# Single high and low steps on TensorE, and normalisation of three groups on GpSimd by (multiply, add)

## The chip, the cores and the metric

The kernel runs on the 8 cores of one Trainium2 chip. Every core runs the same program on its own part of the data and no core waits for another. The time is that of the slowest core, in microseconds (us). Each core has five engines with an instruction queue each, worked off in order: TensorE (PE, with its weight loads PEld), VectorE (DVE), ScalarE (ACT), GpSimd (POOL) and SyncE (SP, which only issues DMAs here). Only semaphores order one engine against another.

## The reference

Three residual blocks follow each other on x of shape (4, 1024, 128), all in float32:

```
x = x + 0.5 * ffn(layernorm(x))          # 128 -> 512 -> 512 -> 128, weights +1 or -1, relu between
x = x + attention(layernorm(x))          # one head of 128; scores q k^T are not scaled
x = x + 0.5 * ffn(layernorm(x))          # the same ffn weights

theta = 0.5 + 0.2 * sigmoid(qk) + 0.15 * tanh(qk) + 0.1 * relu(qk)
attention = (softmax(theta) @ v) @ Wo.T + bo
```

## The kernel before, in words

**Tiling.** Core 2b + h has the 512 queries of half h of batch entry b. It computes the first ffn and the keys and values for all 1024 tokens of that entry (its own half first), and the scores, the attention and the second ffn for its own 512. Tokens go in tiles of 128 and in groups of two tiles (PAIR, 256 tokens): groups 0 and 1 are its own half and 2 and 3 the other one in the first ffn; groups 4 and 5 are its own tokens again in the second ffn.

**High and low parts.** Most matrix products take their operands in a narrower float32 form. To keep the precision, an operand is split: ScalarE writes a rounded high part out of PSUM (`x_high`, `h1_high`, `h2_high`, `key_high`, `query_high`), and VectorE subtracts it from the full value to give the low part (`x_low`, `h1_low` and so on). TensorE then multiplies the weights with both and adds the two in PSUM. A score block takes three such products (high by high, high by low, low by high) of 512 columns.

**Stages.** First ffn: transposes of x, `layer_0` (8 matmuls of 256 columns a group), `layer_1` (32), `layer_2` (8), transposes back, the residual on VectorE. Then the layernorm of the attention: `statistics` and `aggregate` on VectorE give the mean and the variance, `reciprocal_std` on GpSimd (an add and a power, L360 and L363) gives 1/std, and `normalise` (L694) on VectorE writes `xn`, two tiles of 128x128 a group. TensorE transposes `xn` (`transpose_keys`, L1057), ScalarE and VectorE write the keys' high and low parts and the full keys (`key_full`) for the values. Then queries, scores, and for each of 8 score blocks (half h of the keys, query tile j): `relu_max` (L709), `shift_add` (L714) and `add_full` (L719) on VectorE, `tanh_half`, `tanh_full` (L444, L448) and `exps` (L452) on ScalarE, `transpose_theta` (L1080) and `attend` (L1085) on TensorE. Last the second ffn and two stores.

**What sets the order.** Every engine's order is written out by hand, call by call. The tables at the head (`STATISTICS`, `SCORES`, ...) repeat that order, and `nth` turns a place in a table into the semaphore value to wait for. PSUM has eight banks; the tables `..._BANK` say which block of results lies in which bank, so a bank's next user waits for the readers of the one before it. `tanh_h`, `tanh_f` and `p_t` hold four score blocks at a time, `key_f` and `ffn_t` two groups.

**The start.** 24 matmuls on zeros run on TensorE while the first DMAs are under way. Then come the transposes of the first two tiles, the first weights (`centred_weights`, L994, which ScalarE and VectorE write out for half of the columns each), three more matmuls on zeros, the transposes of group 1, and `layer_0`.

Of the kernel before, what the change touches and what calls it, by code (L numbers as in the profile page):

```python
# [17 lines left out]
START, STOP, DONE = 1, 2, 4  # L18
# [3 lines left out]
CENTRED = [1, 0]  # L22
LAYER_0 = [(0, 0), (0, 1), (1, 0), (1, 1), (3, 1), (3, 0), (2, 1), (2, 0), (4, 1), (4, 0), (5, 1), (5, 0)]
LAYER_1 = [(0, 0), (0, 1), (1, 0), (1, 1), (3, 1), (3, 0), (2, 0), (2, 1), (4, 1), (4, 0), (5, 0), (5, 1)]
# [3 lines left out]
VALUES = [(1, 1), (0, 1), (0, 0), (1, 0), (3, 1), (3, 0), (2, 0), (2, 1)]  # L28
QUERIES = [0, 1]
SCORES = [(0, 0), (0, 1), (0, 2), (0, 3), (1, 0), (1, 2), (1, 1), (1, 3)]  # L30
THETA_TRANSPOSES = [(0, 0), (0, 1), (0, 2), (1, 0), (1, 1), (1, 2), (0, 3), (1, 3)]
ATTENDS = [(0, 0), (0, 1), (0, 2), (1, 0), (1, 1), (1, 2), (0, 3), (1, 3)]
X_TILE_TRANSPOSES = [(4, 1), (4, 0), (5, 0), (5, 1)]
LAYER_2_BY_TOKEN = [(5, 0), (5, 1)]
X_HIGH = [0, 1, 3, 2, 4, 5]
FIRST_ACT = [0]
H1_HIGH = [(0, 0), (0, 1), (1, 0), (1, 1), (3, 1), (3, 0), (2, 1), (2, 0), (4, 1), (4, 0), (5, 1), (5, 0)]
H2_HIGH = [(0, 0), (0, 1), (1, 0), (1, 1), (3, 1), (3, 0), (2, 0), (2, 1), (4, 1), (4, 0), (5, 0), (5, 1)]
# [4 lines left out]
VALUE_OUT = [1, 0, 2, 3]  # L43
TANH_HALF = [(0, 0), (0, 1), (0, 2), (0, 3), (1, 0), (1, 1), (1, 2), (1, 3)]
TANH_FULL = [(0, 1), (0, 0), (0, 2), (0, 3), (1, 0), (1, 1), (1, 2), (1, 3)]
EXPS = [(0, 0), (0, 1), (0, 2), (1, 0), (1, 1), (1, 2), (0, 3), (1, 3)]
RESCALES = [1, 0, 2, 3]
SAVES = [0, 1, 2, 3]
STATISTICS = [(0, 0), (3, 0), (2, 0), (1, 0), (0, 1), (1, 1), (3, 1), (2, 1), (5, 2), (4, 2)]
AGGREGATES = [(0, 0), (2, 0), (3, 0), (1, 0), (0, 1), (1, 1), (3, 1), (2, 1), (4, 2), (5, 2)]  # L50
X_LOW = [0, 1, 3, 2, 4, 5]
FIRST_DVE = [1]
MIDDLE_DVE = [1, 0, 3, 2]
H1_LOW = [(0, 0), (0, 1), (1, 0), (1, 1), (3, 1), (3, 0), (2, 1), (2, 0), (4, 1), (4, 0), (5, 1), (5, 0)]
H2_LOW = [(0, 0), (0, 1), (1, 0), (3, 1), (1, 1), (3, 0), (2, 0), (2, 1), (4, 0), (4, 1), (5, 0), (5, 1)]
RESIDUALS = [0, 1, 3, 2, 4]
NORMALISED_DVE = [0, 1, 3, 2]
KEY_LOW = [0, 1, 3, 2]
QUERY_LOW = [0, 1]
RELU_MAX = [(0, 0), (0, 1), (0, 2), (0, 3), (1, 0), (1, 1), (1, 2), (1, 3)]  # L60
SHIFT_ADD = [(0, 0), (0, 1), (0, 2), (1, 0), (1, 1), (1, 2), (0, 3), (1, 3)]
THETA = [(0, 1), (0, 0), (0, 2), (1, 0), (1, 1), (1, 2), (0, 3), (1, 3)]
MAXIMUM_STEPS = [1, 0, 2, 3]
DENOMINATORS = [0, 1, 2, 3]
JOINS = [0, 1, 2, 3]
RECIPROCALS = [0, 1, 2, 3]
X2 = [0, 1, 2, 3]
RESIDUAL_TILES = [(5, 0), (5, 1)]
TOKEN_FACTORS = [0, 3, 2, 1, 4, 5]
RECIPROCAL_STDS = [0, 1, 3, 2]  # L70
ATTENTION = [(0, 0), (0, 1), (0, 2), (0, 3), (1, 0), (1, 1), (1, 2), (1, 3)]


W0_BANK, S_BANK = (4, 6), 5
WO_BANK, W_QUERY_BANK, W_VAL_BANK = 7, 0, 3
X_BANK = (0, 1, 4, 1, 6, 7)
Z1_BANK = ((0, 5), (3, 6), (6, 1), (1, 5), (4, 0), (2, 3))
Z2_BANK = ((0, 7), (5, 2), (1, 4), (3, 4), (1, 0), (5, 3))
Y_BANK = (0, 5, 5, 6, 2, None)
Y_TILE_BANK = (6, 7)  # L80
FFN_T_BANK = (7, 3, 0, 7, 4, None)
KEY_BANK = (6, 2, 0, 5)
VALUE_BANK = (3, 4, 3, 4)
QUERY_BANK = (7, 6)
SCORE_BANK = ((1, 7, 6, 2), (5, 2, 7, 0))
THETA_BANK = ((3, 1, 4, 6), (4, 4, 5, 7))
ATT_BANK = ((6, 3, 2, 4), (1, 3, 2, 6))
# [7 lines left out]
def macaron_kernel(nc, x, w, b, bo, k0, k1, k2, s, out):  # L95
# [19 lines left out]
    with ExitStack() as ctx:  # L115
# [3 lines left out]
        def sem(name):  # L119
# [29 lines left out]
        ffn_t = sb("ffn_t", [P, 2, PAIR])  # L149
# [3 lines left out]
        rstd = sb("rstd", [P, 2, 2 * NJ])  # L153
        token_scale = sb("token_scale", [P, 3, 2, 2 * NJ])
# [7 lines left out]
        key_f = sb("key_f", [P, 2, PAIR])  # L162
# [41 lines left out]
        z1_ps = sem("z1_ps")  # L204
# [18 lines left out]
        queries_ps = sem("queries_ps")  # L223
        query_high_done = sem("query_high_done")
        query_low_done = sem("query_low_done")
        scores_ps = sem("scores_ps")
# [16 lines left out]
        normalised_dve = sem("normalised_dve")  # L243
        first_weights_act = sem("first_weights_act")
        z2_ps = sem("z2_ps")
# [6 lines left out]
            sem("const_step"), sem("mag_step"), sem("factor_step"), sem("rstd_step"))  # L252
        out_done = sem("out_done")
# [61 lines left out]
        def _(pool):  # L315
# [57 lines left out]
            token_factor(0)  # L373
            pool.wait_ge(k2_in, 16)
            last_weights()
            pool.wait_ge(aggregates_done, nth(AGGREGATES, 3, 0))
            token_factor(3)
            token_factor(2)
# [3 lines left out]
            reciprocal_std(0)  # L382
            pool.wait_ge(aggregates_done, nth(AGGREGATES, 1, 1))
            reciprocal_std(1)
            pool.wait_ge(aggregates_done, nth(AGGREGATES, 3, 1))
            reciprocal_std(3)
            pool.wait_ge(aggregates_done, nth(AGGREGATES, 2, 1))
            reciprocal_std(2)
            pool.wait_ge(aggregates_done, nth(AGGREGATES, 4, 2))
# [5 lines left out]
        def _(act):  # L395
# [36 lines left out]
            def key_full(g):  # L432
                nc.scalar.activation(key_f[:, g % 2, :], key_ps(g), ACT.Identity, bias=1.0).then_inc(key_full_done, 1)
# [906 lines left out]
```

## Time and profile before

| what | value |
|---|---|
| three runs | 72.78, 72.86 and 73.55 us, median 72.86 |
| the profiled execution | 72.81 us, its slowest core's span 70.8 us |
| spans of the eight cores | 69.8 to 70.8 us |
| PE busy | 65.0 us (92%), 506 instructions |
| PEld, weight loads | 61.1 us (86%), 506 |
| DVE busy | 54.3 us (77%), 164 |
| ACT busy | 38.1 us (54%), 85 |
| POOL busy | 14.0 us (20%), 43 |
| the chain of waits, by engine | PE 71%, DVE 22%, ACT 2%, issue 1% |

A matmul's row starts where TensorE takes it up and ends where its last result is written; the next one starts long before that. So a busy PE need not be at full rate: the distance between starts tells the rate. Everything here is from the slowest core of the profiled execution; the 2.0 us between its span and its time lie before the first and after the last instruction.

### The profile page before, as it was taken

Reading aid. Unit: us, or ns where it says so; the run is one execution under the profiler, and the core shown is the slowest. Engines: PE = TensorE matmul, PEld = TensorE weight load, DVE = VectorE, ACT = ScalarE, POOL = GpSimd, SP = SyncE. Lnnn points to the kernel's source line nnn. Section 1 sums busy time; section 2 is a strip of 40 time slices with the busy share of each in tenths; the row PEclk is TensorE's granted clock in tenths of the full one; section 3 lists DMA queues with packets and bytes.
Section 4 is the critical chain, followed back from the end, with each engine's and each line's share of the span. In section 5 each row is a group of like instructions: output and inputs, shape, how many; then the busy total and the mean of one; then the engine's idle time right before and its main releaser. Section 6 shows DMA issues by size and latency. Waiting matters only on the chain.

```text
span 70.8 us, 1365 instructions; the slowest of 8 cores (69.8 to 70.8 us)
## 1 busy us (share of the span) xinstructions
PE 65.0 (92%) x506; PEld 61.1 (86%) x506; DVE 54.3 (77%) x164; ACT 38.1 (54%) x85; POOL 14.0 (20%) x43
## 2 busy tenths in 40 slices
PE   4999999999999999979996597999999999999950
PEld 4967999999999999969984485999998999999940
DVE  1068989981846978998999999999899694781660
ACT  0724537334439622387769957997565802924400
POOL 5302850007542005450040000000000000192000
PEclk9999999999999999999999999999999999999997
DMA  0798400000000000000000000000000000000003
GB/s 1 208 157 246 128 0 0 9 0 0 0 0 0 0 0 14 0 0 0 0 5 0 0 0 0 0 0 9 0 0 0 0 0 0 0 9 0 0 16 133
DMA packets 2248, 1.66 MB, mean 23 GB/s; under 512 B 322, under 2 KB 2114, under 8 KB 2242
## 3 DMA queue, kind: packets, MB, share of 16 engines
q1 hardware_dynamic: 1826, 1.31, 7.4%
q10 hardware_dynamic: 416, 0.26, 1.2%
q8 instruction: 4, 0.07, 0.4%
q14 instruction: 2, 0.02, 0.1%
HBM read 1.31 MB, written 0.26 MB: 22 GB/s over the span
## 4 chain that ended last, share of the span: by engine, by line
PE 71%; DVE 22%; ACT 2%; issue 1%
PE bank L1022 27%; PE bank L1085 11%; PE bank L1013 9%; PE bank L1032 5%; DVE terms L709 4%; PE bank L1091 4%; PE bank L1080 4%; DVE x_sb L671 4%; PE bank L983 3%; DVE terms L714 3%; DVE stats L684 3%; DVE xn L694 2%; DVE terms L719 2%; PE bank L1066 2%; PE bank L994 1%; PE bank L1042 1%
## 5 line engine op out<-in xcount | busy, mean ns | idle before, releaser
L1022 PE MATMUL bank<-h,w 128*128 128x256 f32 x192 | 25.1, 281 | 0.0
L1022 PEld LDWEIGHTS bank<-h,w 128*128 128x128 f32 x192 | 23.3, 188 | 0.2 <-DVE h L660 0.2
L660 DVE SCALAR_TENSOR_TENSOR h<-bank,h 128x512 fp32r<-128x512 f32 x24 | 15.9, 685 | 7.7 <-ACT h L416 7.5
L416 ACT ACTIVATE h<-bank 128x512 fp32r<-128x512 f32 x24 | 14.0, 598 | 13.2 <-PE bank L1022 6.8
L1085 PE MATMUL bank<-value,p_t 128*128 128x130 f32 x64 | 8.6, 276 | 0.4 <-ACT p_t L452 0.4
L1085 PEld LDWEIGHTS bank<-value,p_t 128*128 128x128 f32 x64 | 7.9, 191 | 0.7 <-ACT p_t L452 0.6
L1013 PE MATMUL bank<-xn_t,w 128*128 128x256 f32 x48 | 8.1, 311 | 0.0
L348 POOL TENSOR_TENSOR token_scale<-mean_var,eps_mhalf 128x2 f32<-128x2 f32 x6 | 1.3, 222 | 33.2 <-DVE mean_var L689 33.1
L1013 PEld LDWEIGHTS bank<-xn_t,w 128*128 128x128 f32 x48 | 7.1, 218 | 0.3 <-ACT w L400 0.2
L1066 PE MATMUL bank<-key_t,query_t 128*128 128x512 f32 x24 | 6.6, 411 | 0.4 <-DVE key_t L699 0.4
L684 DVE BATCH_NORM_STATS2 stats<-x_sb 128x6 f32<-128x128 f32 x20 | 4.7, 282 | 2.7 <-DMA x_sb<-x_dram 2.6
L1032 PE MATMUL bank<-h,w 128*128 128x256 f32 x40 | 6.2, 287 | 0.0
L714 DVE SCALAR_TENSOR_TENSOR terms<-terms,row_max,tanh_h 128x512 f32<-128x512 f32 x8 | 5.9, 746 | 0.0
L448 ACT ACTIVATE tanh_f<-bank 128x512 f32<-128x512 f32 x8 | 5.0, 623 | 1.1 <-DVE terms L709 1.1
L452 ACT ACTIVATE p_t<-bank 128x512 f32<-128x512 f32 x8 | 4.9, 610 | 1.1 <-PE bank L1080 1.1
L719 DVE SCALAR_TENSOR_TENSOR terms<-tanh_f,terms 128x512 f32<-128x512 f32 x8 | 5.5, 686 | 0.0
L1066 PEld LDWEIGHTS bank<-key_t,query_t 128*128 128x128 f32 x24 | 4.2, 188 | 1.3 <-DVE key_t L699 0.6
L1032 PEld LDWEIGHTS bank<-h,w 128*128 128x128 f32 x40 | 5.2, 189 | 0.0
L444 ACT ACTIVATE tanh_h<-bank 128x512 f32<-128x512 f32 x8 | 4.8, 616 | 0.6 <-DVE terms L709 0.6
L411 ACT ACTIVATE xn_t<-bank 128x256 fp32r<-128x256 f32 x6 | 2.3, 380 | 4.8 <-PE bank L983 4.8
L1080 PE MATMUL bank<-ident,terms 128*128 128x128 f32 x32 | 4.7, 276 | 0.0
L351 POOL TENSOR_TENSOR token_scale<-token_scale,eps_mhalf 128x2 f32<-128x2 f32 x6 | 4.3, 725 | 0.5
(83 smaller groups left out, 85.0 us busy)
## 6 DMA issues: line engine op xcount, KB each, us to landing
k_u<-k_dram ACTq DMA_DIRECT2D x2, 128.0 KB, 3.6
x_sb<-x_dram SPq DMA_DIRECT2D x2, 128.0 KB, 3.3
x_sb<-x_dram SPq DMA_DIRECT2D x1, 256.0 KB, 5.3
w_raw<-w_dram SPq DMA_DIRECT2D x1, 256.0 KB, 5.6
out_dram<-x_sb SPq DMA_DIRECT2D x2, 128.0 KB, 1.7
k_u<-k_dram SPq DMA_DIRECT2D x1, 128.0 KB, 4.4
k_u<-k_dram SPq DMA_DIRECT2D x1, 64.0 KB, 5.0
bo_wide<-bo_dram SPq DMA_DIRECT2D x1, 64.0 KB, 4.7
```

The costliest lines, as they stand in the source:

```text
L416: nc.scalar.activation(out_ap, z, ACT.Relu).then_inc(done, 1)
L448: nc.scalar.activation(tanh_f[:, place(h, j) % 4, :], score_ps(h, j), ACT.Tanh).then_inc(tanh_full_done, 1)
L660: nc.vector.scalar_tensor_tensor(out_ap, z, 0.0, high.bitcast(F32), ALU.max, ALU.subtract).then_inc(done, 1)
L684: last = nc.vector.bn_stats(stats[:, ln, j, :], x_sb[:, j, :])
L714: nc.vector.scalar_tensor_tensor(terms[:, h, j, :], terms[:, h, j, :], row_max[:, h, j:j + 1], tanh_h[:, place(h, j) % 4, :], ALU.subtract ...
L719: nc.vector.scalar_tensor_tensor(terms[:, h, j, :], tanh_f[:, place(h, j) % 4, :], K_TANH / (K_SIGMOID / 2), terms[:, h, j, :], ALU.mult, ...
L1013: last = nc.tensor.matmul(bank[Z1_BANK[g][p]][:, i * PAIR:(i + 1) * PAIR], w0[:, 2 * p + i, :], xn_t[:, slot(g), part, :], start=(part == ...
L1022: last = nc.tensor.matmul(z, w1[:, t, i, :], h1[:, slot(g), part, t, :], start=(part == HI and bool(at & START)), stop=(part == LO and boo ...
L1032: last = nc.tensor.matmul(bank[Y_BANK[g]][:, 0:PAIR], w2[:, t, :], h2[:, slot(g), part, t, :], start=(part == HI and bool(at & START)), st ...
L1066: last = nc.tensor.matmul(out_ap, lhs(a), rhs(c), start=(n == 0), stop=(n == 2))
L1080: last = nc.tensor.transpose(theta_ps(h, j)[:, cols], terms[:, h, j, cols], ident[:])
L1085: last = nc.tensor.matmul(att_ps(h, j), p_t[:, place(h, j) % 4, t * P:(t + 1) * P], value[:, h * NJ + t, :], start=(t == 0), stop=(t == NJ ...
```

## The change

**Steps.** On TensorE the functions `layer_0`, `layer_1`, `layer_2`, `layer_2_by_token`, `queries` and `scores` no longer take a high and a low part together. Each step is now one part alone (two matmuls, or one for queries and scores), so that the steps on high parts can be placed before the low part exists. The matmuls are the same ones and as many; their order is new.

**Normalisation.** `normalise` of groups 0, 1 and 2 is taken from VectorE and given to GpSimd, behind `reciprocal_std` of the same group, as x * rstd + (-mean * rstd). The shift takes two more small instructions for a group. Group 3 stays on VectorE.

**Order and room.** The orders on all engines and the tables of banks are new. `tanh_h`, `tanh_f` and `p_t` now hold all eight score blocks, `key_f` four groups and `ffn_t` five. The transposes of group 1 of x stand behind the first `layer_0` and the first step of `layer_1`.

```diff
-NORMALISED_DVE = [0, 1, 3, 2]
+NORMALISED_DVE = [3]
+NORMALISED_POOL = [0, 1, 2]
...
-SCORES = [(0, 0), (0, 1), (0, 2), (0, 3), (1, 0), (1, 2), (1, 1), (1, 3)]
+SCORES = [(0, 0), (0, 1), (0, 2), (0, 3), (1, 2), (1, 3), (1, 0), (1, 1)]
...
-        tanh_h = sb("tanh_h", [P, 4, CH])
-        tanh_f = sb("tanh_f", [P, 4, CH])
-        p_t = sb("p_t", [P, 4, CH])
+        tanh_h = sb("tanh_h", [P, 2, NJ, CH])
+        tanh_f = sb("tanh_f", [P, 2, NJ, CH])
+        p_t = sb("p_t", [P, 2, NJ, CH])
...
+            def normalise(g):
+                n = unit(g)
+                k = NORMALISED_POOL.index(g)
+                nc.gpsimd.tensor_tensor(shift[:, 0, n], mean_var[:, 1, n, 0], rstd[:, 1, n],
+                                        ALU.mult).then_inc(shift_step, 1)
+                pool.wait_ge(shift_step, 2 * k + 1)
+                nc.gpsimd.tensor_scalar(shift[:, 1, n], shift[:, 0, n], -1.0, None, ALU.mult).then_inc(shift_step, 1)
+                pool.wait_ge(shift_step, 2 * k + 2)
+                for j in TILES[g]:
+                    last = nc.gpsimd.tensor_scalar(xn[:, j, :], x_sb[:, j, :], rstd[:, 1, j:j + 1],
+                                                   shift[:, 1, j:j + 1], ALU.mult, ALU.add)
+                last.then_inc(normalised_pool, 1)
...
+            def run_steps(steps, products, done):
+
+                for *what, at in steps:
+                    made = list(products(*what))
+                    for n, (out_ap, lhs, rhs) in enumerate(made):
+                        last = nc.tensor.matmul(out_ap, lhs, rhs, start=(n == 0 and bool(at & START)),
+                                                stop=(n == len(made) - 1 and bool(at & DONE)),
+                                                skip_group_check=True)
+                    if at & DONE:
+                        last.then_inc(done, 1)
...
             def layer_1(g, steps):
-                for i, t, *flags in steps:
-                    at = flags[0] if flags else 0
-                    z = bank[Z2_BANK[g][i // 2]][:, i % 2 * PAIR:(i % 2 + 1) * PAIR]
-                    for part in (HI, LO):
-                        last = nc.tensor.matmul(z, w1[:, t, i, :], h1[:, slot(g), part, t, :],
-                                                start=(part == HI and bool(at & START)),
-                                                stop=(part == LO and bool(at & STOP)))
-                    if at & DONE:
-                        last.then_inc(z2_ps, 1)
+                def products(p, t, part):
+                    for i, z in enumerate(halves(Z2_BANK[g][p])):
+                        yield z, w1[:, t, 2 * p + i, :], h1[:, slot(g), part, t, :]
+                run_steps(steps, products, z2_ps)
...
+            pe.wait_ge(first_weights_act, nth(FIRST_ACT, 0))
+            layer_0(0, [(0, 0, START)])
+            pe.wait_ge(x_low_done, nth(X_LOW, 0))
+            layer_0(0, [(0, 1, DONE)])
+            pe.wait_ge(first_weights_dve, nth(FIRST_DVE, 1))
+            layer_0(0, [(1, 0, START), (1, 1, DONE)])
+            pe.wait_ge(h1_high_done, nth(H1_HIGH, 0, 0))
+            pe.wait_ge(middle_dve, nth(MIDDLE_DVE, 1))
+            layer_1(0, [(1, 1, 0, START)])
             pe.wait_ge(x_in[1], 16)
             transpose_pair(1)
...
+            scores(0, 3, [(1, 0, 0), (0, 0, DONE)])
+            pe.wait_ge(normalised_pool, nth(NORMALISED_POOL, 2))
+            transpose_keys(2)
+            pe.wait_ge(tanh_full_done, nth(TANH_FULL, 0, 1))
+            values(3, 0)
+            values(1, 1)
+            pe.wait_ge(key_high_done, nth(KEY_HIGH, 2))
+            scores(1, 0, [(1, 0, START), (0, 0, 0)])
```

On GpSimd, the difference at the place where 1/std of groups 3 and then 2 is computed (L360 and L363), with the token factor of group 2 (L348 to L354, needed by its residual), the shift (L369, L372) and the two tiles (L375):

```order
 L360 TENSOR_TENSOR rstd<-mean_var,eps_mhalf 128x2 [waits aggregates_done]
 L363 TENSOR_TENSOR rstd<-rstd,eps_mhalf 128x2 [waits rstd_step]
+L348 TENSOR_TENSOR token_scale<-mean_var,eps_mhalf 128x2
+L351 TENSOR_TENSOR token_scale<-token_scale,eps_mhalf 128x2 [waits factor_step]
+L354 TENSOR_SCALAR token_scale<-token_scale,ffn_scale 128x2 [waits factor_step]
 L360 TENSOR_TENSOR rstd<-mean_var,eps_mhalf 128x2 [waits aggregates_done]
 L363 TENSOR_TENSOR rstd<-rstd,eps_mhalf 128x2 [waits rstd_step]
+L369 TENSOR_TENSOR shift<-mean_var,rstd 128x2 [waits reciprocal_stds]
+L372 TENSOR_SCALAR shift<-shift 128x2 [waits shift_step]
+L375 TENSOR_SCALAR xn<-x_sb,rstd,shift 128x128 [waits shift_step]
+L375 TENSOR_SCALAR xn<-x_sb,rstd,shift 128x128
```

Four instructions were added behind the power of group 2 (and of groups 0 and 1, further up), each waiting for the one before it but the last; the token factor of group 2 has moved here from a place further up.

On TensorE, before, from the last scores of half 0 (key_t, query_t) over the transposes of xn for group 2 (L1057) to the first attend (L1085):

```order
L1066 MATMUL bank<-key_t,query_t 128x512 x5
L1057 MATMUL bank<-ident,xn 128x128 [waits normalised_dve]
L1057 MATMUL bank<-ident,xn 128x128
L1061 MATMUL bank<-w_val,key_f 128x128
L1061 MATMUL bank<-w_val,key_f 128x128 [waits key_full_done]
L1061 MATMUL bank<-w_val,key_f 128x128
L1066 MATMUL bank<-key_t,query_t 128x512 [waits key_low_done]
L1066 MATMUL bank<-key_t,query_t 128x512 x5
L1066 MATMUL bank<-key_t,query_t 128x512 [waits tanh_full_done]
L1066 MATMUL bank<-key_t,query_t 128x512 x2
L1080 MATMUL bank<-ident,terms 128x128 [waits theta_done]
L1080 MATMUL bank<-ident,terms 128x128 x7
```

The same place in the changed kernel (the transposes of xn are L1075, values L1079, scores L1034, transposes of theta L1095):

```order
L1034 MATMUL bank<-key_t,query_t 128x512 x2
L1075 MATMUL bank<-ident,xn 128x128 [waits normalised_pool]
L1075 MATMUL bank<-ident,xn 128x128
L1079 MATMUL bank<-w_val,key_f 128x128 [waits tanh_full_done]
L1079 MATMUL bank<-w_val,key_f 128x128
L1034 MATMUL bank<-key_t,query_t 128x512 [waits key_high_done]
L1034 MATMUL bank<-key_t,query_t 128x512 x3
L1095 MATMUL bank<-ident,terms 128x128 [waits theta_done]
L1095 MATMUL bank<-ident,terms 128x128 x3
L1034 MATMUL bank<-key_t,query_t 128x512 [waits tanh_half_done]
L1079 MATMUL bank<-w_val,key_f 128x128
L1034 MATMUL bank<-key_t,query_t 128x512
```

The transposes of xn now wait for GpSimd; the scores of half 1 wait for the high part of the keys first and for the low part only later, and the first transposes of theta stand between them.

## Rows read from the trace of the kernel before

**Rows 1.** Windows: start to end, length; busy us (x instructions) of each engine; PEclk, DMA.

```profile
30.20:34.50 4.30, 3.87 (x34) 3.59 (x32) 4.10 (x16) 3.11 (x10) 0.90 (x2) 1.00 0.00 0
34.50:44.02 9.52, 7.71 (x42) 6.05 (x40) 9.52 (x27) 7.69 (x19) 0.88 (x2) 1.00 0.00 1
44.02:56.50 12.48, 12.47 (x103) 11.79 (x103) 11.51 (x34) 9.89 (x25) 0.00 (x0) 1.00 0.01 1
```

**Rows 2.** Waits of all engines: us in total, times, longest; those of TensorE.

```profile
PE bank L1061 <- ACT key_f L433: 1.0, 1, 1.0
...
PE bank L1057 <- DVE xn L694: 0.4, 1, 0.4
...
PE bank L1085 <- ACT p_t L452: 0.4, 1, 0.4
PE bank L1066 <- DVE key_t L699: 0.4, 1, 0.4
```

**Rows 3.** The chain of waits in order of time: start, us, what.

```profile
14.54 1.81 PE bank L1022 x16
...
44.02 1.16 PE bank L1085 x8
...
45.62 0.69 PE bank L1066 x3
...
47.77 0.90 PE bank L1085 x8
48.66 0.45 PE bank L1080 x4
...
53.94 0.60 PE bank L1080 x4
...
56.57 1.61 PE bank L1022 x12
```

**Rows 4.** Timeline of the start: start, us, engine, line, operation; idle before it.

```profile
4.82 1.03 PE L994 MATMUL bank<-k_u,centre 128*128 128x256 fp8e4 x4
...
5.89 0.47 ACT L400 ACTIVATE w<-bank,half_sign 128x256 fp32r<-128x256 f32 x1 [1.10 <-PE bank L994]
5.97 0.63 PE L983 MATMUL bank<-ident,x_sb 128*128 128x128 f32 x2
6.42 3.13 PE L1013 MATMUL bank<-xn_t,w 128*128 128x256 f32 x16
```

**Rows 5.** Groups of instructions on GpSimd: busy us, mean ns of one.

```profile
L354 POOL TENSOR_SCALAR token_scale<-token_scale,ffn_scale 128x2 f32<-128x2 f32 x6 | 1.7, 291 | 0.6
...
L367 POOL TENSOR_SCALAR w<-k_u 128x512 fp32r<-128x512 uint8 x1 | 0.6, 626 | 0.0
```

**Rows 6.** Timeline of GpSimd and VectorE around 8 and around 28.5 us.

```profile
7.40 0.87 DVE L629 TENSOR_SCALAR w<-k_u,half_sign 128x512 fp32r<-128x512 uint8 x2
...
8.00 0.83 POOL L351 TENSOR_TENSOR token_scale<-token_scale,eps_mhalf 128x2 f32<-128x2 f32 x1
...
28.29 0.25 DVE L689 BATCH_NORM_AGGREGATE mean_var<-stats 128x2 f32<-128x6 f32 x2
...
28.61 0.19 POOL L360 TENSOR_TENSOR rstd<-mean_var,eps_mhalf 128x2 f32<-128x2 f32 x1 [0.66 <-DVE mean_var L689]
...
28.89 0.69 POOL L363 TENSOR_TENSOR rstd<-rstd,eps_mhalf 128x2 f32<-128x2 f32 x1
28.94 0.59 DVE L694 TENSOR_SCALAR xn<-x_sb,mean_var,rstd 128x128 f32<-128x128 f32 x2
```

**Rows 7.** Timeline of the attention: two in a row on ScalarE and VectorE, a hand-over.

```profile
43.86 1.09 ACT L444 ACTIVATE tanh_h<-bank 128x512 f32<-128x512 f32 x2
...
44.87 1.41 DVE L714 SCALAR_TENSOR_TENSOR terms<-terms,row_max,tanh_h 128x512 f32<-128x512 f32 x2
...
47.60 1.06 PE L1085 MATMUL bank<-value,p_t 128*128 128x130 f32 x8
47.80 0.60 ACT L452 ACTIVATE p_t<-bank 128x512 f32<-128x512 f32 x1
```

More of the change, by code:

```diff
@@ L1008, in fold_value @@
                 nc.tensor.matmul(bank[W_VAL_BANK][:, 0:D], w_bias[:, 2, :], wo_t[:], start=True, stop=True).then_inc(w_val_ps, 1)
-            def layer_0(g, p):
-                for i in range(2):
-                    for part in (HI, LO):
-                        last = nc.tensor.matmul(bank[Z1_BANK[g][p]][:, i * PAIR:(i + 1) * PAIR], w0[:, 2 * p + i, :],
-                                                xn_t[:, slot(g), part, :], start=(part == HI), stop=(part == LO))
-                last.then_inc(z1_ps, 1)
@@ L1028, in layer_2 @@
-            def layer_2(g, steps):
-                for t, *flags in steps:
-                    at = flags[0] if flags else 0
-                    for part in (HI, LO):
-                        last = nc.tensor.matmul(bank[Y_BANK[g]][:, 0:PAIR], w2[:, t, :], h2[:, slot(g), part, t, :],
-                                                start=(part == HI and bool(at & START)),
-                                                stop=(part == LO and bool(at & STOP)))
-                    if at & DONE:
-                        last.then_inc(y_ps, 1)
@@ L1038, in layer_2_by_token @@
-            def layer_2_by_token(g, i, steps):
-                for t, *flags in steps:
-                    at = flags[0] if flags else 0
-                    for part in (HI, LO):
-                        last = nc.tensor.matmul(bank[Y_TILE_BANK[i]][:, 0:D],
-                                                h2[:, slot(g), part, t, i * P:(i + 1) * P], w2[:, t, :],
-                                                start=(part == HI and bool(at & START)),
-                                                stop=(part == LO and bool(at & STOP)))
-                    if at & DONE:
-                        last.then_inc(y_tile_ps, 1)
+            def run_steps(steps, products, done):
[7 more added lines that the diff above has]
+                        last.then_inc(done, 1)
@@ new lines, in halves, with layer_0, products @@
+            def halves(bank_no):
+                return [bank[bank_no][:, i * PAIR:(i + 1) * PAIR] for i in range(2)]
+            def layer_0(g, steps):
+                def products(p, part):
+                    for i, z in enumerate(halves(Z1_BANK[g][p])):
+                        yield z, w0[:, 2 * p + i, :], xn_t[:, slot(g), part, :]
+                run_steps(steps, products, z1_ps)
+            def layer_1(g, steps):
+                def products(p, t, part):
+                    for i, z in enumerate(halves(Z2_BANK[g][p])):
+                        yield z, w1[:, t, 2 * p + i, :], h1[:, slot(g), part, t, :]
+                run_steps(steps, products, z2_ps)
@@ new lines, in _ @@
+            layer_1(1, [(0, 2, 1, 0)])
+            layer_0(3, [(1, 1, DONE)])
+            layer_1(1, [(1, 3, 1, START)])
+            layer_1(0, [(0, 2, 0, DONE)])
+            pe.wait_ge(h1_low_done, nth(H1_LOW, 3, 0))
+            layer_1(3, [(1, 0, 0, START)])
+            layer_1(0, [(1, 3, 0, DONE)])
+            layer_1(1, [(1, 3, 0, 0), (0, 1, 1, 0)])
+            layer_1(3, [(1, 1, 0, 0)])
+            pe.wait_ge(h1_high_done, nth(H1_HIGH, 3, 1))
+            layer_1(3, [(1, 2, 0, 0)])
@@ new lines, in _ @@
+            layer_1(1, [(1, 2, 1, 0)])
+            pe.wait_ge(h1_low_done, nth(H1_LOW, 3, 1))
+            layer_1(3, [(0, 3, 1, START)])
+            layer_0(2, [(0, 1, DONE)])
+            layer_1(3, [(1, 1, 1, 0)])
+            layer_1(1, [(1, 1, 1, 0), (1, 1, 0, 0), (1, 0, 1, 0)])
+            layer_1(3, [(0, 1, 1, 0)])
+            layer_1(1, [(0, 0, 0, 0)])
+            layer_1(3, [(0, 0, 0, 0)])
+            layer_1(1, [(0, 0, 1, 0), (1, 0, 0, 0)])
+            layer_1(3, [(1, 2, 1, 0)])
@@ L1160, in _ @@
[L1160 to L1172 removed]
+            layer_2(0, [(1, 1, 0), (0, 0, DONE)])
```

910 lines of the change are left out of this document (476 added, 434 removed).

## The prediction, made before the change was run

> **What bounds it now.** I read the windows first, then the waits, then the chain in order of time. In the windows the reader is to see where TensorE has room: from 30.20 to 34.50 us it is busy 3.87 of 4.30 us, from 34.50 to 44.02 us 7.71 of 9.52, behind that 12.47 of 12.48 [rows 1]. So the two middle windows hold 2.24 us of idle time. The waits name them: 0.4 us for `xn` of group 1 from VectorE, 1.0 us for the full keys of group 2 from ScalarE, 0.4 us for their low part, 0.4 us for the first exponentials, 2.2 us together [rows 2]. VectorE is busy 9.52 of 9.52 us there [rows 1], so these waits end when its queue gets there. Outside that stretch a microsecond is gained only where TensorE's queue runs with smaller hitches. Its rates come from the chain: 16 matmuls of 256 columns in 1.81 us (0.113 each), three of 512 in 0.69 (0.23), an `attend` of eight in 0.90, four transposes in 0.45 [rows 3]. The chain's pieces behind 44 us that took longer than these rates are its hitches: 1.16 us for eight, 0.60 for four, 1.61 for twelve (at 0.113: 1.36), 0.26, 0.16 and 0.25 too much [rows 3].
>
> The profiled execution took 72.81 us, 0.05 under the median of the runs; the sum is made against it.
>
> **The change, part by part.** The matmuls are the same and as many, so only waits can change. I follow the new order on each engine with the durations of the rows: TensorE at the rates above; two equal 512-column instructions on ScalarE in 1.09 us, so the second starts 0.49 behind the first; on VectorE 0.66 [rows 7]; 0.20 us from the moment TensorE could start the next matmul to the start of the reader (47.60 and 47.80) [rows 7].
>
> *Start.* ScalarE's half of the first weights is now built first, so it needs two of the four matmuls that take 1.03 us, and `layer_0` can start about 0.4 us before 6.42 [rows 4]. The transposes of group 1 stood in the shadow of that wait, at 5.97 [rows 4]; now they stand behind `layer_0` and cost 0.43 there (the next starts at 6.42). `layer_1` now waits for the first `h1_high`, about 0.1. Two more changes from transposes to matmuls with split operands cost some 0.09 each, an estimate: the piece of twelve that took 0.25 too much [rows 3] begins with one and holds a short wait besides. Net 0.2 us later at the end of `layer_1` of group 2: 30.45 us, where the old order, with the same work done, stands at 30.28. In between I find no wait that VectorE or ScalarE does not meet in time.
>
> *GpSimd.* What is added to a group's chain: shift, negation and two tiles. The add takes 0.19, the power 0.69, each starts 0.08 behind its forerunner [rows 6]; the shift I price as the add (0.19), the negation as the two-element multiply (0.29) [rows 5]. No row shows a 128x128 multiply and add on GpSimd. From below it is bound by the two-element multiply with a scalar from memory, 0.29, from above by the 512-element one, 0.63 [rows 5]. I take 0.40: 0.29 and 128 of the 512 elements' share of the difference, rounded up. It is nearest to the lower row, having a quarter of the elements of the upper. Two tiles, the second overlapping by 0.05, make 0.75. From the end of `aggregate` to `xn`: 0.08 + 0.19 + 0.08 + 0.70 + 0.09 + 0.19 + 0.08 + 0.29 + 0.09 + 0.75 = 2.5 us. On VectorE the two tiles took 0.59 [rows 6]; taking three groups off frees 1.5 us there at 0.51 each (28.94 to the next instruction), but only VectorE's queue gains that.
>
> Group 0 has room: its aggregate ends near 24.6, `xn` at 27.1, TensorE comes at 27.6. Group 1: aggregate 28.26, `xn` 30.79, TensorE at 30.68, a wait of 0.15. Group 2 decides. Its aggregate now stands behind the second `relu_max`, which needs the second score block (TensorE done at 35.2, 0.24 for the reader, 0.69 for itself); the aggregate ends at 36.35 and `xn` at 38.9. TensorE has finished the scores of half 0 at 37.13. **It waits 1.8 us**, with the values and all scores of half 1 behind it. The old kernel came to those transposes without waiting.
>
> *What goes.* Behind them, the high part of the keys is enough for the first scores of half 1: a wait of 0.2 at 39.8, in place of the 1.0 and 0.4 us. The wait for the first exponentials goes, since two transposes and half a score block lie between. An idle TensorE costs more than its idle time, since its pipeline drains: the eight of an `attend` last 1.06 us from first start to last end [rows 7], but the next starts 0.90 behind the first [rows 3], so 0.16 each time. The four old waits cost 2.2 + 4 x 0.16 = 2.85 us; the new ones, counted from where the next could have started, 0.15 + 0.1 (for `ffn_out` of group 2) + 1.8 + 0.2 = 2.25. Gain 0.6. Three more changes between kinds of matmul cost 0.25.
>
> So the first `attend` starts at 44.22, not 44.02, but with one block of theta (0.44) transposed already: 0.25 us ahead, which is 0.2 - 0.6 + 0.25 = -0.15 by the terms and 0.25 by the walk; I take -0.2.
>
> *From there to the end.* The old hitches of 0.26, 0.16, 0.25 and three more of the kind, 0.11 to 0.14 each, make 1.04 us. In the new order ScalarE runs without a break from 43.4 to about 53.5 and VectorE nearly so; TensorE meets them within 0.1 us at each block, and waits 0.2 and 0.07 for the last two tiles of x; with five changes of kind that is 0.7. Gain 0.35. The second ffn and the stores have the same work and, by the same walk, no wait.
>
> **Sum:** -0.2 - 0.35 = -0.55: 72.81 - 0.55 = 72.26, so **72.2 us**.
>
> Buffers for all eight blocks cost nothing and take waits away that the above has counted; if they did not, ScalarE's tanh of half 1 would wait.
>
> **A page against the row.** GpSimd's first power took 0.83 us, and the later one 0.69, and at that time VectorE ran two 512-element instructions from SBUF [rows 6]; it was also the first of its kind, so the row does not tell which. The Trainium skill, GPSIMD Engine Reference, section 1 Specifications, says that GpSimd shares its SBUF interfaces with VectorE and contends with VectorE instructions that have two SBUF inputs. `shift_add` is such a one and runs beside `normalise` of group 2. The introduction of the same page calls VectorE about twice as fast at ordinary elementwise work; by that the two tiles would take about 1.02 us, an estimate, in place of 0.75, and the sum would be 0.5 us worse.
>
> **Rivals.**
> *Slower, by GpSimd.* Groups 1 and 2 lie on the path one to one, since TensorE waits for both. At 0.63 a tile the pair takes 1.21, so 0.46 more a group and 0.9 in all; 20% more on the rest of the chain (as 0.83 to 0.69) 0.35 a group, 0.7 in all: 72.2 + 1.6 = 73.8. It decides from 2.8 us between aggregate and `xn` on (0.3 more a group eats the gain). For it: the 0.83, and tiles of 128x128 have no row. Against: 1/std on GpSimd took 0.19 and 0.69 beside busy VectorE queues later [rows 6].
>
> *No gain, by ScalarE.* Its 21 instructions from 43.4 to 53.5 have no slack. Its rows last 0.60 to 0.62 each, and if the distance is 0.52 and not 0.49, 0.6 us come in as waits of `attend`: 72.8. For it: before, that window left ScalarE 2.6 us idle (9.89 of 12.48 [rows 1]), and now it has nearly none. Against: the 0.49 is a row [rows 7].
>
> *More gain.* At 0.29 a tile groups 1 and 2 save 0.15 and 0.2; where the slowest core's DMA for group 1 of x comes late, `layer_0` no longer waits for it, which can give 0.3: 71.6.
>
> *That the change does not do what it says*: its orders show the tiles on GpSimd and the parts in steps of their own, so no.
>
> **Chances.** The forecast (71.9 to 72.5) 0.42, more gain 0.15, no gain 0.24, slower by GpSimd 0.19. The range of 8 in 10 reaches from the middle of the gaining rival, 71.3, to that of the slow one, 73.5. One per cent, which is about what this measurement can tell from none, lies at 72.1 and 73.5: faster 0.40, same 0.40, slower 0.20.
>
> **What would show it.** Right: `xn` of group 2 comes 2.4 to 2.6 us behind its aggregate; TensorE's longest wait, 1.6 to 2.0 us, is that of its transposes for GpSimd; the first `attend` starts near 44.2; ScalarE is busy all but 0.5 us from 43.5 to 53.5; `layer_1` of group 2 ends near 30.5. Wrong: tiles over 0.5 us on GpSimd, waits of `attend` for exponentials of more than 0.3 us together, a wait in the first ffn, or a first `layer_0` that does not start by 6.1.

## The result, and the profile after

| kernel | runs | median | lowest to highest |
|---|---|---|---|
| before | 4 | 73.20 us | 72.78 to 74.07 |
| with the change | 4 | 74.58 us | 74.14 to 75.00 |

The ratio is 1.017, with a 95% interval of 1.010 to 1.024: slower by 1.0 to 2.4%, where 72.2 us was forecast. (The medians in this document are of all executions; the ratios leave out a kernel's slow ones, those more than 1.5% above its fastest or with one die slower at a lower clock, among them one of 79.3 us in the first set of "wait filled, 27 zeros", and none is given where too few are left.) The profiled execution took 75.0 us. From its page, of core 7, the slowest: the span, the busy times, and the TensorE clock in 40 slices of the span.

```profile
span 73.2 us, 1379 instructions; the slowest of 8 cores (70.1 to 73.2 us)
...
PE 67.5 (92%) x506; PEld 64.0 (87%) x506; DVE 53.6 (73%) x158; ACT 37.8 (52%) x85; POOL 18.0 (25%) x55
...
PEclk9999999999999999999999659999999999999999
```

VectorE has 0.7 us less work and GpSimd 4.0 us more, as meant. What was not foreseen stands in the clock row: a 6 and a 5, where the old kernel's windows from 30.20 to 56.50 us have 1.00 [rows 1]. All cores of the changed kernel, with span and mean granted clock:

```profile
core 0: 70.1 us, clock 0.990
core 1: 72.3 us, clock 0.970
core 2: 70.6 us, clock 0.993
core 3: 71.9 us, clock 0.967
core 4: 70.4 us, clock 1.000
core 5: 73.2 us, clock 0.977
core 6: 71.7 us, clock 0.976
core 7: 73.2 us, clock 0.977
```

Before, the cores took 69.8 to 70.8 us at 0.994 to 1.000. Now three of eight take 70.1 to 70.6, and the five at 0.967 to 0.977 take 71.7 to 73.2. Windows of core 7 (columns as in [rows 1]) show where:

```profile
37.00:40.60 3.60, 1.52 (x11) 1.04 (x10) 3.58 (x12) 3.03 (x7) 2.54 (x6) 1.00 0.01 2
40.60:44.00 3.40, 3.40 (x13) 2.91 (x14) 3.34 (x6) 1.92 (x5) 0.00 (x0) 0.51 0.00 0
44.00:47.50 3.50, 3.50 (x27) 3.23 (x26) 2.16 (x6) 2.04 (x5) 0.00 (x0) 0.99 0.00 0
```

In the first stretch TensorE stands idle for over 2 us. In the second its clock is granted at half, the 1.2 GHz level, and it issues 13 instructions; then it is back at 2.4 GHz. The timeline of TensorE on core 7 (start, us, engine, line, operation, idle before):

```profile
37.74 0.71 PE L1034 MATMUL bank<-key_t,query_t 128*128 128x512 f32 x2
40.53 0.63 PE L1075 MATMUL bank<-ident,xn 128*128 128x128 f32 x2 [2.08 <-POOL xn L375]
40.95 1.06 PE L1079 MATMUL bank<-w_val,key_f 128*128 128x128 f32 x4
41.66 2.05 PE L1034 MATMUL bank<-key_t,query_t 128*128 128x512 f32 x4
...
46.96 0.50 PE L1100 MATMUL bank<-value,p_t 128*128 128x130 f32 x3
```

and the same steps on core 4, whose clock stayed at 1.0:

```profile
36.27 0.71 PE L1034 MATMUL bank<-key_t,query_t 128*128 128x512 f32 x2
39.08 0.44 PE L1075 MATMUL bank<-ident,xn 128*128 128x128 f32 x2 [2.10 <-POOL xn L375]
39.35 0.61 PE L1079 MATMUL bank<-w_val,key_f 128*128 128x128 f32 x4
39.99 1.20 PE L1034 MATMUL bank<-key_t,query_t 128*128 128x512 f32 x4
...
44.21 1.06 PE L1100 MATMUL bank<-value,p_t 128*128 128x130 f32 x8
```

Both cores wait alike for `xn` of group 2. From those transposes to the first `attend` core 7 needs 6.43 us and core 4 needs 5.13; over the five cores that fell it is 6.41 to 6.71. So a fall costs 1.3 to 1.6 us. The other 1.45 us between the two lie ahead: on cores 5 and 7 the clock first rose to 1.0 at 9.78 and 9.92 us, on the others by 6.54. The trace's clock records begin with this first rise, so the clock row and the mean clock count the time ahead of it as 1.0. The matmuls show that it was not; on core 7:

```profile
5.87 2.08 PE L1034 MATMUL bank<-xn_t,w 128*128 128x256 f32 x8
7.78 0.79 PE L1034 MATMUL bank<-h,w 128*128 128x256 f32 x2
```

The eight matmuls of 256 columns start 0.24 us apart (7.78 less 5.87, by eight), where the rate later is 0.113 [rows 3]. One core of the old kernel's profile has such a late rise too (core 3, at 8.64): its slowest, on which the prediction was built.

The chain on GpSimd, of group 2 on core 7, and `shift_add` of VectorE, which runs beside it:

```profile
37.59 0.20 POOL L360 TENSOR_TENSOR rstd<-mean_var,eps_mhalf 128x2 f32<-128x2 f32 x1 [3.10 <-DVE mean_var L711]
37.86 0.71 POOL L363 TENSOR_TENSOR rstd<-rstd,eps_mhalf 128x2 f32<-128x2 f32 x1
38.65 0.20 POOL L369 TENSOR_TENSOR shift<-mean_var,rstd 128x2 f32<-128x2 f32 x1
38.94 0.56 POOL L372 TENSOR_SCALAR shift<-shift 128x2 f32<-128x2 f32 x1
39.60 0.88 POOL L375 TENSOR_SCALAR xn<-x_sb,rstd,shift 128x128 f32<-128x128 f32 x2
...
38.01 1.41 DVE L736 SCALAR_TENSOR_TENSOR terms<-terms,row_max,tanh_h 128x512 f32<-128x512 f32 x2
```

This answers [rows 5] and [rows 6]: add and power as priced, a pair of tiles 0.88 for 0.75, the negation 0.56 for 0.29, and 2.98 us from the aggregate's end (37.50) to `xn`.

### The profile page after: what moved, and what is told of

It is laid out like the page before. It is cut to its first block, busy times and chain, and to the rows that moved or that the text cites. A ratio compares the mean times of both kernels' runs of the same rounds, so it can differ in the third digit from the quotient of the medians.

```text
span 73.2 us, 1379 instructions; the slowest of 8 cores (70.1 to 73.2 us)
## 1 busy us (share of the span) xinstructions
PE 67.5 (92%) x506; PEld 64.0 (87%) x506; DVE 53.6 (73%) x158; ACT 37.8 (52%) x85; POOL 18.0 (25%) x55
## 4 chain that ended last, share of the span: by engine, by line
PE 78%; DVE 9%; POOL 7%; issue 2%; ACT 1%
PE bank L1034 49%; PE bank L1100 10%; PE bank L1095 5%; PE bank L1106 4%; PE bank L1002 3%; POOL xn L375 2%; PE bank L1079 2%; DVE x_sb L693 2%; POOL rstd L363 2%; DVE terms L731 2%; PE bank L1075 1%; PE bank L1013 1%; DVE stats L706 1%; POOL shift L372 1%; PE bank L1070 1%
## 5 line engine op out<-in xcount | busy, mean ns | idle before, releaser
L1034 PE MATMUL bank<-h,w 128*128 128x256 f32 x232 | 32.9, 290 | 0.0
L1034 PEld LDWEIGHTS bank<-h,w 128*128 128x128 f32 x232 | 29.9, 194 | 0.1
L348 POOL TENSOR_TENSOR token_scale<-mean_var,eps_mhalf 128x2 f32<-128x2 f32 x6 | 1.3, 220 | 32.7 <-DVE mean_var L711 32.7
L1034 PE MATMUL bank<-xn_t,w 128*128 128x256 f32 x48 | 9.2, 315 | 0.0
L1034 PE MATMUL bank<-key_t,query_t 128*128 128x512 f32 x24 | 8.6, 468 | 0.0
L1034 PEld LDWEIGHTS bank<-xn_t,w 128*128 128x128 f32 x48 | 7.6, 214 | 0.1
L1034 PEld LDWEIGHTS bank<-key_t,query_t 128*128 128x128 f32 x24 | 4.6, 212 | 0.5
L1095 PE MATMUL bank<-ident,terms 128*128 128x128 f32 x32 | 4.8, 285 | 0.0
L1095 PEld LDWEIGHTS bank<-ident,terms 128*128 128x128 f32 x32 | 4.1, 150 | 0.4 <-issue 0.2
L1106 PE MATMUL bank<-zeros 128*128 128x128 bf16 x27 | 3.3, 313 | 1.0 <-DVE zeros L634 1.0
```

What stands on the lines that cost most here:

```text
L1034: last = nc.tensor.matmul(out_ap, lhs, rhs, start=(n == 0 and bool(at & START)), stop=(n == len(made) - 1 and bool(at & DONE)), skip_group ...
L1095: last = nc.tensor.transpose(theta_ps(h, j)[:, cols], terms[:, h, j, cols], ident[:])
L1106: nc.tensor.matmul(bank[b_][:, 0:P], zeros[:], zeros[:], start=True, stop=True)
```

## The experiments

**The theory**: the standstill makes TensorE's clock fall on part of the cores, and with eight cores, of which the slowest counts, one is nearly always hit. **The rivals**: the wait costs its own length and the clock little; or the new order of steps costs the time; or the start does. Four or five runs or more of each kernel, eight cores each; a core counts as fallen with a mean clock under 0.98 (none lies between 0.977 and 0.988). Each ratio is to the executions of the old kernel that were taken beside that kernel, for the change to the 73.20 above:

| kernel | median us | ratio to before, interval | cores fallen | median span, not fallen | slowest core, median | time outside the span |
|---|---|---|---|---|---|---|
| before, three sets | 73.76, 73.44, 73.58 | 1 | 6 of 480 | 70.5 to 70.6 | 71.4 to 71.7 | 2.0 |
| the change | 74.58 | 1.017 [1.010, 1.024] | 12 of 32 | 70.4 | 72.8 | 1.8 |
| wait filled | 73.62 | none given | 0 of 32 | 70.5 | 71.8 | 1.8 |
| (subtract, multiply) | 75.12 | 1.015 [1.005, 1.026] | 17 of 32 | 70.6 | 73.1 | 2.0 |
| group 2 on VectorE | 74.23 | 0.998 [0.992, 1.005] | 0 of 80 | 70.2 | 71.7 | 2.6 |
| all on VectorE | 74.25 | none given | 0 of 32 | 70.7 | 72.1 | 2.2 |
| before, stalled | 78.45 | 1.066 [1.054, 1.077] | 40 of 40 | none | 76.3 | 2.1 |
| (multiply, subtract) | 75.33 | 1.021 [1.007, 1.036] | 22 of 40 | 71.4 | 73.5 | 1.8 |
| 27 zeros | 74.45 | 1.017 [1.010, 1.024] | 26 of 40 | 70.3 | 72.7 | 1.8 |
| before, 27 zeros | 73.12 | 0.999 [0.996, 1.003] | 0 of 96 | 70.7 | 71.1 | 2.0 |
| wait filled, 27 zeros | 72.81 | 0.993 [0.990, 0.996] | 0 of 96 | 70.7 | 71.0 | 1.8 |
| group 2 on VectorE, 27 zeros | 73.41 | 0.999 [0.995, 1.002] | 0 of 80 | 70.4 | 70.8 | 2.6 |
| the same, GpSimd's steps kept | 72.91 | 0.995 [0.992, 0.999] | 0 of 80 | 70.4 | 70.8 | 2.1 |

The old kernel shows a fall too, on 6 of 480 cores; what brings it about there, no trace shows.

### The wait filled

```diff
+            pe.wait_ge(residual_done, nth(RESIDUALS, 2))
+            keep_warm(36, 0)
             pe.wait_ge(normalised_pool, nth(NORMALISED_POOL, 2))
             transpose_keys(2)
```

> The changed kernel with 36 matmuls of zeros on TensorE (into the bank that keys(2) overwrites next) ahead of the wait for xn of group 2. The wait itself stays: keys(2) still starts about 3.0 us after the aggregate. Theory (the granted clock falls because TensorE stands for 2.2 us, and that is most of the loss): the clock stays at 1.0 between 39 and 45 us on every core, the stretch of 3.4 us at half the clock goes, and the slowest core gets back 1.5 to 1.7 us: 72.9 us (72.6 to 73.3), ratio to before 0.99 to 1.00. Rival (the GpSimd chain alone costs the time, the clock is a side show): 74.4 to 74.7, ratio 1.015 to 1.02. Second rival (the clock falls for another reason than the standstill, such as what GpSimd or VectorE do): the half clock is still there and the time is 74.4 to 74.7.

TensorE's timeline on core 4, and the page's clock row:

```profile
36.35 0.71 PE L1034 MATMUL bank<-key_t,query_t 128*128 128x512 f32 x2
36.91 2.18 PE L1106 MATMUL bank<-zeros 128*128 128x128 bf16 x36
39.16 0.44 PE L1075 MATMUL bank<-ident,xn 128*128 128x128 f32 x2
...
PEclk9999999999999999999999999999999999999996
```

The transposes start where they did (39.16, against 39.08 on core 4 without the zeros), and no core of 32 falls. The time is 73.62 where before has 73.76 on that chip: the loss is gone. The forecast of 72.9 was 0.7 too low, since in three of four executions one core takes 71.7 to 72.2 us (in the profile core 7, with the late rise); the fourth has no such core and took 72.42. The chain on GpSimd is as long as ever and the transposes start as late, so the first rival falls: the wait's length alone does not make the kernel slower than the old one. The second falls with the clock.

### A standstill in the old kernel

```diff
             reciprocal_std(2)
+            pool.wait_ge(reciprocal_stds, nth(RECIPROCAL_STDS, 2))
+            for i in range(8):
+                last = nc.gpsimd.tensor_scalar(unused[:, i, :], x_sb[:, 4 + i % 2, :], rstd[:, 1, 4:5], rstd[:, 1, 5:6],
+                                               ALU.mult, ALU.add)
+            last.then_inc(stalled, 1)
...
+            pe.wait_ge(stalled, 1)
             transpose_keys(2)
```

> The kernel before, nothing of the change in it, with eight unused tiles of multiply and add on GpSimd behind the power of group 2, for which keys(2) waits: GpSimd is busy from 36.4 to about 39.9 us, so TensorE stands for about 2.2 us ahead of keys(2). Theory (a standstill of this length in front of keys(2) makes the granted clock fall on part of the cores, whatever brought it about): several of the eight cores show 0.5 for 3.4 us after the standstill, as 12 of 32 cores did in the changed kernel; the standstill costs up to 2.2 us itself on every core, the fall another 1.5 on those that show it: slowest core 73.5 to 74.5, time 75.5 to 76.5. Rival (the fall comes from the new order of steps): all clocks at 0.99 to 1.0, time 74.5 to 76.

The longest waits of TensorE, and the page's clock row:

```profile
PE bank L1064 <- POOL unused L393: 3.2, 1, 3.2
PE bank L1068 <- ACT key_f L440: 1.0, 1, 1.0
...
PEclk9999999999999999999999555699999999999999
```

The stall came out longer than meant, 3.2 us, since a tile of this kind took 0.55 here, and the time of 78.45 us lies above both forecasts. All 40 cores fell, four of the eight profiled ones for 6.8 us instead of 3.4. Nothing of the change is in this kernel, so the new order is not needed for a fall. Over the kernels, which differ in more than this wait, the count goes with the standstill: two waits of 0.9 and 0.6 us (group 2 on VectorE) 0 of 80 cores, 2.1 us 12 of 32 and 26 of 40, 2.4 to 2.5 us (the two kernels with a subtraction, below) 17 of 32 and 22 of 40, 3.2 us 40 of 40. The Trainium skill, TensorE: Matmul & The Clock Gate, Part 1, calls the low clock the default state, which activity lifts; the zeros agree with it, as they compute nothing that is used and hold the clock at 1.0.

### Group 2, or all groups, on VectorE

```diff
-NORMALISED_DVE = [3]
-NORMALISED_POOL = [0, 1, 2]
+NORMALISED_DVE = [3, 2]
+NORMALISED_POOL = [0, 1]
...
             shift_add(0, 1)
+            dve.wait_ge(reciprocal_stds, nth(RECIPROCAL_STDS, 2))
+            normalise(2)
             shift_add(0, 0)
```

> The changed kernel with group 2 normalised on VectorE again (two instructions, between the two shift-adds of half 0 that run beside the chain); groups 0 and 1 stay on GpSimd. Theory: aggregate ends 37.5, add and power 38.6, VectorE is free at 38.7 and takes 0.59, so xn at about 39.3 instead of 40.5: the wait at keys(2) goes from 2.25 to 1.1 us, and the second shift-add of half 0 is 0.6 later, which the first transposes of theta (start after 43) don't feel. 72.2 (71.8 to 72.6) without a fall of the clock, 73.5 with it on some core. Rival (the order of the steps is the loss, not where group 2 is normalised): 74 or more.

TensorE's waits there, on the slowest core:

```profile
PE bank L1075 <- DVE xn L714: 0.9, 1, 0.9
PE bank L1079 <- ACT tanh_f L466: 0.6, 1, 0.6
```

No core falls, and the spans are the shortest of all (median 70.2). But the wait for `xn` is 1.2 us shorter and the span only 0.2 to 0.3: behind it TensorE now waits for ScalarE's `tanh_full`, which the long wait had hidden. So group 2's chain is not on the path one to one, as far as a kernel shows it in which VectorE has two tiles more. The time of 74.23 missed the forecast of 72.2: in eight of ten executions the slowest core took 71.5 to 71.9 us, as in the profile core 4, whose clock first rose at 9.97, and 2.6 us lie outside the span, where the old kernel has 2.0. With groups 0 and 1 on VectorE as well:

> The changed kernel with all four groups normalised on VectorE, in the changed order of steps: GpSimd's part of the change is undone and the order alone is left. Theory: as with group 2 alone on VectorE, within 0.3 us of it (groups 0 and 1 cost VectorE 0.59 us each where it has idle time, and save TensorE the 0.29 us wait for group 1): 72.2 (71.8 to 72.7). Rival (the new order itself costs the time): 73.5 or more, and no gain over the changed kernel. Second rival (VectorE is the bound in the middle and needs GpSimd's help): 0.5 us or more above the kernel with group 2 alone on VectorE.

No core falls, and the median span is 70.65 us, 0.45 more than with group 2 alone. So GpSimd helps the spans with groups 0 and 1, by about as much as the second rival there said (0.5 us), and costs them 0.2 to 0.3 with group 2. The times do not show it: 74.25 against 74.23, since 0.4 us less lies outside the span, and both missed 72.2 with a core whose clock rose late. The new order alone costs the cores nothing: 70.65 against 70.6 before.

### Fewer instructions on GpSimd

```diff
-                    last = nc.gpsimd.tensor_scalar(xn[:, j, :], x_sb[:, j, :], rstd[:, 1, j:j + 1],
-                                                   shift[:, 1, j:j + 1], ALU.mult, ALU.add)
+                    last = nc.gpsimd.tensor_scalar(xn[:, j, :], x_sb[:, j, :], mean_var[:, 1, j, 0:1],
+                                                   rstd[:, 1, j:j + 1], ALU.subtract, ALU.mult)
```

> The changed kernel with GpSimd normalising as (subtract, multiply) with the mean and the reciprocal deviation as per-partition operands: the two small instructions (shift 0.20 us and negation 0.56 us) and their hand-overs go. Theory: the chain from aggregate to xn goes from 3.0 to about 2.0 us, the wait at keys(2) from 2.25 to 1.3 us: 0.95 us less on every core; and if the shorter standstill no longer makes the clock fall, another 1.6 us on the cores that fell: 72.2 (71.9 to 72.6); if it still falls on one core of eight, 73.6. Rival (a tile of subtract and multiply takes clearly longer on GpSimd than one of multiply and add, 0.45 to 0.5 us): chain 2.5 us or more, time 74 and above.

and with (multiply, subtract) and the shift as it is, so that only the negation goes:

> The changed kernel with tiles of (multiply, subtract) on GpSimd, so that the negation (0.56 us and its hand-over) goes and the shift stays. What is open: whether a subtraction in itself makes a tile take 1.06 us instead of 0.44. If it does: chain 3.0 - 0.65 + 2 x 0.62 = 3.6 us, a longer standstill, half of the cores or more fall, 74.8 to 75.8. If only the subtraction of a pointer operand in the first place is slow: chain 2.35 us, standstill 1.6 us, fewer cores fall, 73.5 to 74.5 by the slowest core.

GpSimd's tiles of group 1 and of group 2 in the one, and of group 2 in the other:

```profile
29.60 1.57 POOL L369 TENSOR_SCALAR xn<-x_sb,mean_var,rstd 128x128 f32<-128x128 f32 x2
...
37.67 2.12 POOL L369 TENSOR_SCALAR xn<-x_sb,mean_var,rstd 128x128 f32<-128x128 f32 x2
```

```profile
38.28 1.93 POOL L373 TENSOR_SCALAR xn<-x_sb,rstd,shift 128x128 f32<-128x128 f32 x2
```

In groups 0 and 1 a pair with a subtraction took 1.57 to 1.59 us in both kernels: a subtraction in either place makes a tile 0.79 us instead of 0.44. In group 2 a tile took 1.06 and 0.97; there `shift_add` and `add_full` of VectorE, both with two inputs from SBUF, run beside part of the pair. The chains become 3.3 to 3.4 us, and 17 of 32 and 22 of 40 cores fall. My theory for the first run was wrong, its rival right; the second came out as forecast for a slow subtraction, with a shorter chain (3.4 for 3.6). Its cores that did not fall take 0.8 us more than those of the first, which no run explains. The negation that I took for waste pays for itself.

### The start

```diff
-            keep_warm(24, 7)
+            keep_warm(27, 7)
```

The late rise, from core 7 of the kernel with the filled wait (rise at 9.13 us), and a core of the same kernel with 27 zeros (rise at 6.83):

```profile
3.51 0.65 PE L1002 MATMUL bank<-ident,x_sb 128*128 128x128 f32 x2
4.45 0.58 PE L998 MATMUL bank<-s_row,ones_row 1*128 1x3 f32 x2 [0.29 <-DMA s_row<-s_dram]
```

```profile
3.83 0.64 PE L1002 MATMUL bank<-ident,x_sb 128*128 128x128 f32 x2
4.40 0.58 PE L998 MATMUL bank<-s_row,ones_row 1*128 1x3 f32 x2
```

The one core waits 0.29 us for s, and the row of the three-column matmuls comes 0.94 us behind the transposes; with the zeros TensorE begins later, finds its data, and that distance is 0.57: it comes to these matmuls as late, at 4.40, but without a gap. The eight cores that rose late in the profiles came to these matmuls at 4.18 to 4.48 us, where a core without a wait comes at 4.08; not every core that came so late rose late.

> The kernel with the filled wait and 27 instead of 24 matmuls of zeros at the start, so that TensorE arrives at the transposes of group 0 at 3.83 instead of 3.51 us and waits for no transfer there. In the profiles one core of eight waits 0.1 to 0.4 us there for x or s, rises to 1.0 only at 9 to 10 us, and is the slowest (71.7 where the others have 70.0 to 70.9). Theory (that core's late rise sets the time of the eight): no core rises after 7.2 us, all cores 70.3 to 71.1, time 72.3 to 73.0 where the filled wait alone had 73.6. Rival (the late rise does not hang on these waits, or the 0.3 us are lost on all cores): slowest core still 71.7 or more, time 73.4 to 74.0.

It took 72.88 us (ratio 0.995, 0.992 to 0.998), as forecast. Once more, beside the old kernel with the same start and the change with the start alone:

> The kernel with the filled wait and 27 matmuls of zeros at the start once more, beside the kernel before with the same start, on one chip. Theory: 72.7 to 73.0, ratio 0.993 to 0.997; 0 to 0.4 us below the kernel before with the same start. Rival (what it gained was chance): ratio 1.00.

> The kernel before with 27 instead of 24 matmuls of zeros at the start and nothing of the change. Theory (a late rise on one core of eight sets the time of the kernel before too, whose slowest core has 71.5 to 72.1 where most have 70.0 to 70.9): slowest core 70.9 to 71.2, time 72.9 to 73.2, ratio to before 0.993 to 0.998, so most of what the kernel with filled wait and 27 matmuls gains is the start, and the change itself is worth 0.1 to 0.3 us. Rival (the start of before needs no help, since transposes of group 1 lie in it): 73.4 to 73.8, ratio 1.00 to 1.005.

> The changed kernel with 27 matmuls of zeros at the start, the wait at keys(2) not filled. Theory (the fall of the clock in the middle is the loss, and the start does not touch it): 10 to 16 of 32 cores fall, slowest core 72.3 to 73, time 74.1 to 74.9. Rival (a late rise at the start was what made the changed kernel slower): as with both, 72.6 to 73.0.

In the six profiles with 27 zeros no core of 48 rises after 6.92 us. The changed kernel with 27 zeros alone still falls, on 26 of 40 cores (10 to 16 of 32 were forecast), and stays at 74.45, so the start was not what made it slower. With both it is 72.81, the lowest of all (the last row has 72.91), 0.7% below the old kernel and 2.4% below the changed one. The old kernel with 27 zeros has 73.12, and its slowest core 71.1 us against 71.0. Its median lies 0.46 below that of the old kernel beside it, but the ratio's interval, 0.996 to 1.003, holds 1, so a gain of the old kernel by the start is not shown beyond the noise. Of the 0.3 us between 73.12 and 72.81 0.2 lie outside the span. So what the change gives by itself, with clock and start held, is about 0.1 us of span and 0.2 outside.

The profiles of these two show what is behind the 0.1. The first `attend` starts at 44.5 us in the median of eight cores, against 44.0 in the old kernel; from there to the end they take 26.2 to 26.4 us, against 26.7 to 26.9. So the new order gains 0.6 us in the second part, and 0.45 is lost again on the way to it.

### What lies outside the span

> The kernel with group 2 on VectorE and the same 27 matmuls of zeros at the start. Theory: no late rise, slowest core 70.6 instead of 71.5; what lies outside the span (2.57 us with group 2 on VectorE, 1.80 in the changed kernel, 2.01 before) stays as it is if it belongs to the steps, and changes if it hangs on where the instructions come to lie: 72.4 to 73.2. Rival (start unchanged in effect): 74.0 to 74.4 as without the three matmuls.

> The kernel with group 2 on VectorE and 27 matmuls of zeros at the start, and on GpSimd the five instructions that the changed kernel has for group 2, into a tile that nobody reads. Spans as without them (slowest core 70.6 to 70.9). It asks what the 2.57 us outside the span belong to, which were 1.80 in the changed kernel: if GpSimd's queue, 1.8 to 2.0 and a time of 72.5 to 72.8; if VectorE's or the steps as a whole, 2.5 to 2.6 and 73.2 to 73.5.

The slowest core is 70.8 us in both. Outside lie 2.60 us without the unused GpSimd instructions (four: shift, negation and two tiles, where the expectation says five) and 2.12 with them; each kernel keeps its own value within 0.1 from run to run. So GpSimd's instructions have a part in it, 0.5 us here, but 1.8 did not come back. What the rest hangs on stays open.

## Why the prediction was wrong, point by point

- **The step that failed: "It waits 1.8 us".** The sum priced this standstill at its length alone. It left out that TensorE's clock may fall behind it. The profile shows 1.3 to 1.6 us for a core that falls; 12 cores of 32 fell, at least one in every run. With the wait filled, no core falls and the time goes from 74.58 to 73.62, or with 27 zeros at the start from 74.45 to 72.81: 1.0 and 1.6 us, more than the forecast gain of 0.55. The wait itself was 2.1 us. No rival held the fall.
- **The chain: 2.5 us forecast, 2.98 measured.** The negation was mis-sized (0.29, it took 0.56), and so were the tiles (0.75 a pair, they took 0.88). In groups 0 and 1 the negation took 0.22, in group 2 0.56, beside `shift_add`, which reads two operands from SBUF. The Trainium skill, GPSIMD Engine Reference, section 1 Specifications, has GpSimd contend with such VectorE instructions: by the negation the trace agrees. The pair of tiles took 0.87 to 0.89 in all three groups, but in group 2 it began at 39.60, when `shift_add` had ended (39.42), so it says nothing on this. The prediction's estimate of 1.02 us for the pair was too high: 0.88 is 1.5 times VectorE's 0.59.
- **"One to one": no.** With 1.2 us off group 2's wait the spans gained 0.2 to 0.3. The rival "slower by GpSimd" had a chain over 2.8 us right, but not its price: with the same chain and the wait filled the cores take 70.5 us, as before.
- **The walk through the order.** On core 4, whose clock was 1.0 from 3.99 us on: first `layer_0` at 5.34 (by 6.1 forecast; 5.34 to 5.95 on the eight), `layer_1` of group 2 ended near 30.2 (30.45), first `attend` at 44.21 (44.22), from there to the end 26.23 us against 26.78 before. Its 70.4 us and the 1.8 outside make 72.2, so one undisturbed core comes out as forecast. In part that is luck: it was 0.25 us ahead at the end of `layer_1`, lost as much by the longer wait, and 1.8 lay outside the span where the sum had 2.0. ScalarE was busy 8.77 of 10.0 us from 43.5 to 53.5 where 9.5 was forecast; no `attend` waited for exponentials, so the rival by ScalarE falls.
- **The base.** That walk compared with core 3 of the old kernel, its slowest, whose clock had risen late and whose first `attend` is at 44.02. The other seven come to it at 42.98 to 43.85 us, and those of the changed kernel that did not fall at 43.84 to 44.36: about 0.6 later, not 0.2. Behind it the eight cores take 26.2 to 26.3 us against 26.8 to 27.0: 0.6 less in the median, where 0.2 later there and 0.55 less in all come to 0.75. So the second part of the sum held in the main, the first part compared with a core that had started late, and loss and gain nearly cancel: a median span of 70.5 to 70.6 before stands against 70.4. How much of the loss ahead of `attend` is the longer chain, no run separates.

## What to carry to other kernels

A wait of TensorE of some 2 us, as here, can cost more than its length: look up each core's granted clock before and behind it, and if it cannot be shortened, fill it with matmuls on zeros into a bank that is free. When the slowest of many cores counts, what hits one core in three hits every run; so look at all cores, and build a sum on a typical core and on what makes the slowest one slow, separately. Price an instruction on GpSimd from a row with the same operation, not only with the same shape, and look at what VectorE runs beside it.

## What was not expected of the hardware

- The clock fell behind a standstill of 2.1 us on 12 of 32 and 26 of 40 cores, behind 3.2 us on 40 of 40. With 24 zeros at the start, eight of 64 profiled cores, all with a delay of 0.1 to 0.4 us there, had its first rise at 8.6 to 10.0 us, the others by 6.95; with 27 none of 48 was later than 6.92.
- On GpSimd a 128x128 tile of (multiply, add) took 0.44 us, with a subtraction in either place 0.79, and 0.97 to 1.06 in group 2, beside VectorE's instructions with two inputs from SBUF.
- The time outside the span kept its value in each kernel, 1.8 to 2.6 us, and was moved by 0.5 by four GpSimd instructions that nobody waits for.
